# A four-layer graph network on eight cores: the graph attention's left term and leaky step in one ScalarE function, and a second pair of banks

## The chip, the cores and the metric

The kernel runs on all 8 cores of one Trainium2 chip. Sixteen graphs are spread over the cores, two on each, and the cores exchange nothing. The metric is the device time in microseconds of the slowest core. Below, "@0" and "@1" are the first and the second graph of a core.

## What is computed

Each graph has 512 nodes with 128 features and a 512x512 matrix of small whole numbers, `adj`. Four layers follow each other, and behind each stands a residual and a layer norm:

```python
x = _layernorm(x + L0(x, adj))   # attention of 8 heads over the neighbours, feed-forward, two norms inside
x = _layernorm(x + L1(x, adj))   # graph attention (GAT), below
x = _layernorm(x + L2(x, adj))   # one sum of neighbours and one product for each of 4 relations
x = _layernorm(x + L3(x, adj))   # two steps of root product + two neighbour means, each with elu
```

The second layer is the one whose arithmetic is rearranged:

```python
h = x @ W
el, er = h @ a_l, h @ a_r
e = leaky_relu(el[:, :, None] + er[:, None, :], 0.2)
e = where(adj > 0, e, NEG_BIG)
attn = softmax(e, axis=-1)
return attn @ h
```

## The kernel before, in words

The nodes of a graph lie on 128 partitions in four tiles; two tiles make a half, and most pieces exist once for each half. A piece of work has a name `role.what.number@graph`. The roles are `attn` (scores S, the shift's maximum M, transposed scores and exponential T, weighting V of the first layer), `mid` (from the first layer's output through its two norms to the end of the GAT layer) and `late` (the third and the fourth layer). Each of the five engines has one list of its pieces (`PE_PROGRAM`, `ACT_PROGRAM`, `DVE_PROGRAM`, `POOL_PROGRAM`, `SP_PROGRAM`, lines 75 to 176), and issues them in just that order; what a piece needs from another engine it waits for on a semaphore. The lists interleave the two graphs: while the first graph is in its middle and late part, the second is in its attention, then in its middle part. An engine that stands at a piece holds up all pieces behind it in its list.

**PSUM.** There are eight banks. `ring[0]` to `ring[2]` and the two banks `B` form the ring of five through which the score products go; `C_bank` collects the weighted values; `A_pair`, two banks `A[0]` and `A[1]`, is the working place of the middle part, one bank for each half, for both graphs in turn. So the second graph's middle part begins in `A` when the first one's has left it: `turn_ctx` of the second graph (the transposition of its context, line 706) waits until ScalarE has copied out all four GAT transpositions of the first (`gat_pT_in`). The second graph's GAT sums go into `C_bank` and `ring[2]`, its late part into `ring[0]`, `C_bank` and `ring[2]`.

**GAT.** For each of four tiles of rows n: TensorE leaves the right term er in `A_pair` (`gat_right`, line 751); VectorE adds the mask of missing edges and takes the row maximum in one step (`gat_max`, line 1209), into `big_b`; ScalarE adds the left term el as a bias (`score`, line 966, function Identity); VectorE makes the leaky step, max(0.2 e, e) (`leaky`, line 1234, 128x512); ScalarE takes the exponential with the negated maximum as bias, and its row sum (`gat_exp`, line 971); TensorE transposes (`gat_turn`, line 766); ScalarE copies to SBUF (`gat_turn`, line 975); TensorE sums (`gat_sum`, line 781); VectorE divides and adds the residual (`resid.6` and `resid.7`, line 1200), and the norm's statistics, moments, deviation and apply follow. The row maximum goes through the same arithmetic in `gat_top`, once for each half, on 128x2: three steps of VectorE in one piece, plus el (line 1227), leaky step (line 1229), negation into `gat_low` (line 1231).

**What else lies in these stretches.** On TensorE the second graph's weightings V (line 687), which wait for POOL's multiplication of the exponentials with the mask (line 1406, only for some of the heads), the transpositions of the middle part (line 556: `turn_back`, `turn_z`, `turn_y1`, all behind a VectorE step), the product `wo` (line 715) and the relation sums (line 804). On VectorE the relation masks (`rel_mask`, line 1255), the next-edge mask (`is_one`, line 1263), and the late part's root sum and `pre` sums. On ScalarE each norm's deviation is a logarithm and an exponential (lines 1029 and 1032). ScalarE loads one table of functions at the start (line 1049).

## Time and profile before

| what | us |
|---|---|
| median of 3 runs (185.26, 185.27, 201.2) | 185.27 |
| the profiled execution, device time | 185.32 |
| its span on core 5, the slowest | 183.5 |
| spans of the 8 cores | 182.4 to 183.5 |
| TensorE busy, core 5 | 161.8 |
| VectorE busy | 144.1 |
| ScalarE busy | 115.0 |
| GpSimd busy | 74.9 |

The run of 201.2 us was disturbed and plays no part. The span runs from the first to the last instruction of the core in the trace; the device time has 1.8 us more around it. Busy times are sums over the span; a matmul's duration overlaps with the next one's, so that "from start to start" is the pace at which they follow. The trace's engine names are PE (TensorE; PEld its weight loads), DVE (VectorE), ACT (ScalarE), POOL (GpSimd) and SP. An idle time stands in brackets, with the engine whose work ended it.

### The profile page before, as it was taken

What the parts mean: (1) busy time and instruction counts of PE and PEld (TensorE: products, weight loads), DVE (VectorE), ACT (ScalarE), POOL (GpSimd) and SP (SyncE); (2) the same over time, 40 slices, a digit from 0 to 9 for tenths busy, and PEclk for the clock granted to TensorE, in tenths of its full rate; (3) what the DMA queues carried; (4) which work ended last, traced back from release to release, by engine and by line L of the source; (5) the groups of instructions that cost most, each with busy time, mean ns of one, the idle gap of its engine ahead of it and who ended that gap; (6) DMA issues with size and microseconds to landing.
All of it is one profiled execution on the core that took longest, in us unless ns stands there. A gap on an engine that the chain in (4) does not pass through costs nothing. (4 is left out here: it accounts for less than half of the span.)

```text
span 183.5 us, 3126 instructions; the slowest of 8 cores (182.4 to 183.5 us)
## 1 busy us (share of the span) xinstructions
PE 161.8 (88%) x1004; PEld 99.5 (54%) x1004; DVE 144.1 (79%) x461; ACT 115.0 (63%) x269; POOL 74.9 (41%) x88
## 2 busy tenths in 40 slices
PE   7875998889999999999699997999589999979750
PEld 2232525435444464693234784887469995747540
DVE  4279979869999889989859798668888879355674
ACT  2262117977783778847699855776879964434732
POOL 5596003997999897783672002800000002000000
PEclk9998559999999999999999999999969999999996
DMA  6891939600000000000000000000000000100001
GB/s 115 78 175 37 150 80 264 254 0 0 2 5 0 2 0 4 0 0 0 0 5 0 0 2 4 0 0 4 2 0 0 0 4 0 57 0 2 4 0 57
DMA packets 2464, 5.99 MB, mean 33 GB/s; under 512 B 400, under 2 KB 912, under 8 KB 2192
## 3 DMA queue, kind: packets, MB, share of 16 engines
q0 software_dynamic: 720, 2.10, 8.3%
q1 hardware_dynamic: 1584, 3.43, 5.9%
...
q8 instruction: 8, 0.13, 0.3%
...
## 5 line engine op out<-in xcount | busy, mean ns | idle before, releaser
L1406 POOL TENSOR_TENSOR probs<-probs,allowed 128x512 f32<-128x512 f32 x40 | 47.2, 1214 | 21.6 <-ACT probs L931 21.0
L1132 DVE CUSTOM_DVE_ANT_0 ring<-ring,barred 128x512 f32<-128x512 f32 x42 | 28.7, 713 | 3.6 <-PE ring L639 3.3
L931 ACT ACTIVATE probs<-ring 128x512 f32<-128x512 f32 x37 | 20.7, 600 | 8.1 <-PE ring L672 5.5
L1132 DVE CUSTOM_DVE_ANT_0 B_bank<-B_bank,barred 128x512 f32<-128x512 f32 x22 | 15.2, 711 | 3.3 <-PE ring L639 1.7
L931 ACT ACTIVATE probs<-B_bank 128x512 f32<-128x512 f32 x27 | 15.5, 602 | 3.4 <-PE B_bank L672 1.8
L639 PE MATMUL ring<-k_pack,q_pack 64*128 64x512 f32 x42 | 15.2, 496 | 2.6 <-DVE maxima L1132 1.9
L687 PE MATMUL C_bank<-probs,values 128*32 128x512 f32 x128 | 16.6, 603 | 0.7 <-POOL probs L1406 0.7
L1431 POOL TENSOR_TENSOR skip<-state,rows 128x512 f32<-128x512 f32 x2 | 3.0, 1500 | 32.5 <-DVE state L1159 32.5
L1159 DVE TENSOR_SCALAR state<-state,moments,rstd 128x128 f32<-128x128 f32 x40 | 13.7, 388 | 1.8 <-ACT rstd L1032 1.5
L1029 ACT ACTIVATE log_var<-moments,eps_tile 128x2 f32<-128x2 f32 x24 | 7.0, 292 | 10.0 <-DVE moments L1148 9.9
L662 PE MATMUL ring<-q_pack,k_pack 64*128 64x512 f32 x37 | 12.4, 452 | 0.2 <-DVE maxima L1132 0.2
L1143 DVE BATCH_NORM_STATS2 stats<-state 128x6 f32<-128x128 f32 x48 | 11.3, 280 | 0.4
L1424 POOL TENSOR_TENSOR skip<-state,rows 128x256 f32<-128x256 f32 x4 | 3.8, 949 | 18.5 <-DVE state L1159 18.5
L639 PEld LDWEIGHTS ring<-k_pack,q_pack 64*128 64x128 f32 x42 | 6.2, 193 | 9.4 <-DVE maxima L1132 5.6
L666 PE MATMUL ring<-shift,hot 64*128 64x512 f32 x37 | 10.6, 394 | 0.0
L662 PE MATMUL B_bank<-q_pack,k_pack 64*128 64x512 f32 x27 | 9.8, 468 | 0.5 <-ACT shift L924 0.3
L639 PE MATMUL B_bank<-k_pack,q_pack 64*128 64x512 f32 x22 | 9.7, 530 | 0.2 <-DVE maxima L1132 0.2
L1132 DVE DVE_READ_ACCUMULATOR2_ANT maxima<- 128x1 f32 x64 | 9.0, 140 | 0.0
L666 PE MATMUL B_bank<-shift,hot 64*128 64x512 f32 x27 | 8.3, 390 | 0.0
L662 PEld LDWEIGHTS ring<-q_pack,k_pack 64*128 64x128 f32 x37 | 5.2, 184 | 5.3 <-issue 3.0
L1148 DVE BATCH_NORM_AGGREGATE moments<-stats 128x2 f32<-128x6 f32 x48 | 5.9, 163 | 2.1
L639 PEld LDWEIGHTS B_bank<-k_pack,q_pack 64*128 64x128 f32 x22 | 3.8, 201 | 6.7 <-DVE maxima L1132 3.7
...
## 6 DMA issues: line engine op xcount, KB each, us to landing
...
```

The source lines that it names most:

```text
L639: nc.tensor.matmul(bank_of(g, "S", i), pair_of(q_packs, g, h)[:, t * P:(t + 1) * P], pair_of(k_packs, g, h), start=True, stop=True, tile_p ...
L662: nc.tensor.matmul(bank, pair_of(k_packs, g, h)[:, kt * P:(kt + 1) * P], pair_of(q_packs, g, h), start=True, stop=False, tile_position=pla ...
L666: last = nc.tensor.matmul(bank, hot[at, half, :], shift[g][grp][at, :], start=False, stop=on_pool, tile_position=place_of(h))
L687: last = nc.tensor.matmul(C_bank[j * SLOT:(j + 1) * SLOT, :], values[g][:, kt, grp * GROUP + j, :], probs[n % 4][:, j, :], start=(kt == 0) ...
L931: nc.scalar.activation(probs[slot % 4][:, j, :], bank_of(g, "T", n), ACT.Exp, scale=SCALE).then_inc(exped, 1)
L1029: nc.scalar.activation(third(log_var[g][:, ts(h)]), moments[g][:, ts(h), 1:2], ACT.Ln, bias=eps_tile[:, :]).then_inc(log_ready[role], 1)
L1132: nc.vector.tensor_tensor_reduce(out=bank, in0=bank, in1=barred[g][:, t, :], scale=1.0, scalar=-3e38, op0=ALU.add, op1=ALU.max, accum_out= ...
L1143: last = nc.vector.bn_stats(stats[g][:, t, :], state[g][:, t, :])
L1148: last = nc.vector.bn_aggr(moments[g][:, t, :], stats[g][:, t, :])
L1159: last = nc.vector.tensor_scalar(rows_t, rows_t, moments[g][:, t, 0:1], rstd[g][:, t:t + 1], ALU.subtract, ALU.mult)
L1406: nc.gpsimd.tensor_tensor(probs[n % 4][:, j, :], probs[n % 4][:, j, :], allowed[:, n % TILES, :], ALU.mult).then_inc(masked, 1)
L1424: nc.gpsimd.tensor_tensor(half, state[g][:, ts(n), :], row("g1", PER_HALF), ALU.mult).then_inc(z_scaled, 1)
```

## The change

**The function.** ScalarE's `score` takes the function Prelu with the left term as bias and 0.2 as slope, in place of Identity; the eight `leaky` pieces of VectorE and their semaphore are gone, and the exponential waits for the score itself. `gat_top` is divided among two engines: VectorE adds el, ScalarE (a new piece, 128x2, Prelu) makes the leaky step, and VectorE's negation is a piece of its own, `gat_low`, which waits for it. VectorE has eight large and four small instructions fewer, ScalarE four small ones more.

**The banks.** `ring[0]` and `ring[2]` become one tensor of two neighbouring banks, `ring_pair`, and `ring[1]` is `ring_one`. The middle part of the second graph uses `ring_pair` as the first uses `A_pair`. Its GAT sums go into `C_bank` and `A[1]`, its late part into `A[0]`, `C_bank` and `A[1]`. So `turn_ctx@1` has no wait for the first graph's GAT copies any more; the second pair of feed-forward products of the second graph, which now uses `A`, has it instead. The relation masks have one semaphore for each graph.

**The lists.** All five are written anew. The diff, cut to what the prediction speaks of:

```diff
...
-    next.spread.3@1 attn.T.5@0 attn.S.14@0 attn.V.1@0 attn.S.15@0 attn.T.6@0 attn.T.7@0 attn.M.1@0 next.proj.2@1
+    attn.T.5@0 next.spread.3@1 attn.S.14@0 attn.T.6@0 attn.S.15@0 attn.T.7@0 attn.V.1@0 attn.M.1@0 next.proj.2@1
...
-    attn.S.31@1 late.is_one.0@0 late.rel_mask.1@0 mid.resid.2@0 mid.stats.2@0 mid.moments.2@0 mid.resid.3@0
...
+    attn.S.26@1 attn.S.27@1 mid.apply.1@0 attn.no_edge.0@0 late.rel_mask.1@0 attn.S.28@1 attn.S.29@1 attn.S.30@1
+    attn.S.31@1 mid.resid.2@0 mid.stats.2@0 late.is_one.0@0 mid.moments.2@0 mid.resid.3@0 mid.stats.3@0
...
-        OWN = 3
-        ring = [ctx.enter_context(nc.psum_tensor(f"ring{i}", [P, 512], F32))[:, :] for i in range(OWN)]
+        ring_pair = ctx.enter_context(nc.psum_tensor("ring_pair", [P, 2, 512], F32))
+        ring_one = ctx.enter_context(nc.psum_tensor("ring_one", [P, 512], F32))
+        ring = [ring_pair[:, 0, :], ring_one[:, :], ring_pair[:, 1, :]]
...
+        mid_pair = [A_pair, ring_pair]
+        M = [A, [ring[0], ring[2]]]
...
-        gat_bank = [B, [C_bank[:, :], ring[2]]]
-
-        late_bank = [[B[0], B[1], ring[1]], [ring[0], C_bank[:, :], ring[2]]]
+        gat_bank = [B, [C_bank[:, :], A[1]]]
+
+        late_bank = [[B[0], B[1], ring[1]], [A[0], C_bank[:, :], A[1]]]
...
-            return (ring[0], ring[2])[h] if g and pair else A[h]
+            return A[h] if g and pair else M[g][h]
...
                     pe.wait_ge(ctx_copied, g * 2 + 2)
-                    if g:
-                        pe.wait_ge(gat_pT_in, g * 4)
-                    else:
+                    if g == 0:
                         pe.wait_ge(gat_w_ready, 1)
...
-                    turn(A[h][:, RIGHT], state[g], h).then_inc(ctx_back[h], 1)
+                    turn(M[g][h][:, RIGHT], state[g], h).then_inc(ctx_back[h], 1)
...
                     elif g == 0:
                         pe.wait_ge(ff1_in[h], 1)
+                    else:
+                        pe.wait_ge(gat_pT_in, 4)
...
-                    nc.scalar.activation(big_b[g][:, n, :], big_b[g][:, n, :], ACT.Identity,
-                                         bias=el[g][:, n:n + 1]).then_inc(gat_score, 1)
+                    nc.scalar.activation(big_b[g][:, n, :], big_b[g][:, n, :], ACT.Prelu,
+                                         bias=el[g][:, n:n + 1], alpha=ALPHA).then_inc(gat_score, 1)
+                if what == "gat_top":
+                    act.wait_ge(gat_top_steps[n], g * 3 + 1)
+                    nc.scalar.activation(gat_top[g][:, ts(n)], gat_max[g][:, ts(n)], ACT.Prelu,
+                                         alpha=ALPHA).then_inc(gat_top_steps[n], 1)
                 if what == "gat_exp":
                     act.wait_ge(gat_top_steps[n // PER_HALF], g * 3 + 3)
-                    act.wait_ge(gat_leaky, g * 4 + (n + 1))
+                    act.wait_ge(gat_score, g * 4 + (n + 1))
...
                     nc.vector.tensor_tensor(m, m, el[g][:, ts(n)], ALU.add).then_inc(gat_top_steps[n], 1)
-                    dve.wait_ge(gat_top_steps[n], g * 3 + 1)
-                    nc.vector.scalar_tensor_tensor(top, m, ALPHA, m, ALU.mult, ALU.max).then_inc(gat_top_steps[n], 1)
+                if what == "gat_low":
                     dve.wait_ge(gat_top_steps[n], g * 3 + 2)
...
-                if what == "leaky":
-                    dve.wait_ge(gat_score, g * 4 + (n + 1))
-                    nc.vector.scalar_tensor_tensor(big_b[g][:, n, :], big_b[g][:, n, :], ALPHA, big_b[g][:, n, :],
-                                                   ALU.mult, ALU.max).then_inc(gat_leaky, 1)
...
```

The changed kernel's line numbers lie 3 to 7 above those of before. In the orders below `big_a<-A_pair` is ScalarE's copy of a GAT transposition, `ctx_T<-C_bank` the copy of the second graph's context, `codes1<-codes1` the next-edge mask and `probs2<-codes1`, `probs3<-codes1` relation masks of the second graph (in buffers of the exponentials), and a 0 or 1 behind a tile's name is its graph where the tile has one for each.

VectorE before, from the second half's row maximum of the first graph's GAT to the moments of its first half:

```order
L1227 TENSOR_TENSOR gat_max0<-gat_max0,el0 128x2
L1229 SCALAR_TENSOR_TENSOR gat_top0<-gat_max0 128x2
L1231 TENSOR_SCALAR gat_low0<-gat_top0 128x2
L1234 SCALAR_TENSOR_TENSOR big_b<-big_b 128x512
L1255 TENSOR_SCALAR probs2<-codes1 128x2048
L1200 SCALAR_TENSOR_TENSOR state0<-B_bank0,gat_inv0,state0 128x128 x2
L1143 BN_STATS stats0<-state0 128x6 x2
L1238 RECIPROCAL gat_inv0<-gat_total0 128x2
L1148 BN_AGGR moments0<-stats0 128x2 x2
```
VectorE after, at the same place:

```order
L1234 TENSOR_TENSOR gat_max0<-gat_max0,el0 128x2
L1237 TENSOR_SCALAR gat_low0<-gat_top0 128x2
L1266 TENSOR_SCALAR codes1<-codes1 128x4x512
L1258 TENSOR_SCALAR probs2<-codes1 128x2048
L1241 RECIPROCAL gat_inv0<-gat_total0 128x2
L1258 TENSOR_SCALAR probs2<-codes1 128x2048
L1258 TENSOR_SCALAR probs3<-codes1 128x2048
L1207 SCALAR_TENSOR_TENSOR state0<-B_bank0,gat_inv0,state0 128x128 x2
L1150 BN_STATS stats0<-state0 128x6 x2
L1241 RECIPROCAL gat_inv0<-gat_total0 128x2
L1155 BN_AGGR moments0<-stats0 128x2 x2
```
The leaky steps are gone, the negation stands right behind the maximum although ScalarE's step lies between them, and the next-edge mask and three relation masks stand between it and the residual `state0<-B_bank0,gat_inv0,state0` (`resid.6`).

ScalarE after, at the same place, from the first half's small activation to the exponentials of the second half:

```order
L973 ACTIVATE gat_top0<-gat_max0 128x2
L978 ACTIVATE big_b,gat_total0<-big_b,gat_low0 128x512 x2
L982 ACTIVATE big_a<-A_pair 128x512
L969 ACTIVATE big_b<-big_b,el0 128x512
L982 ACTIVATE big_a<-A_pair 128x512
L941 ACTIVATE ctx_T1<-C_bank 128x512
L973 ACTIVATE gat_top0<-gat_max0 128x2
L978 ACTIVATE big_b,gat_total0<-big_b,gat_low0 128x512 x2
```
The second half's small activation stands behind two copies of GAT transpositions, a score and the context copy.

TensorE before, from the second graph's last weightings to the first graph's last GAT sum:

```order
L687 MATMUL C_bank<-probs,values 32x512 x8
L766 MATMUL A_pair<-wts,big_b 128x128 x4
L687 MATMUL C_bank<-probs,values 32x512 x4
L766 MATMUL A_pair<-wts,big_b 128x128 x4
L781 MATMUL B_bank<-h_nat,big_a 128x128 x8
L766 MATMUL A_pair<-wts,big_b 128x128 x8
L781 MATMUL B_bank<-h_nat,big_a 128x128 x4
L706 MATMUL A_pair<-wts,ctx_T 128x128 x8
L781 MATMUL B_bank<-h_nat,big_a 128x128 x4
```
TensorE after, at the same place, up to the second graph's first `wo`:

```order
L690 MATMUL C_bank<-probs,values 32x512 x16
L769 MATMUL A_pair<-wts,big_b 128x128 x8
L784 MATMUL B_bank<-h_nat,big_a 128x128 x8
L707 MATMUL ring_pair<-wts,ctx_T 128x128 x4
L769 MATMUL A_pair<-wts,big_b 128x128 x4
L707 MATMUL ring_pair<-wts,ctx_T 128x128 x4
L769 MATMUL A_pair<-wts,big_b 128x128 x4
L784 MATMUL B_bank<-h_nat,big_a 128x128 x4
L559 MATMUL ring_pair<-wts,state 128x128 x2
L784 MATMUL B_bank<-h_nat,big_a 128x128 x4
L716 MATMUL ring_pair<-wts,turned 128x128 x2
```
The four last weightings come ahead of all GAT transpositions, the second graph's context transpositions are moved between the first graph's, now in `ring_pair`, and its `turn_back` (line 559) and `wo` (line 716) stand ahead of the relation sums.

VectorE before, at the second graph's GAT (`pre0` are the sums of the first graph's late part):

```order
L1234 SCALAR_TENSOR_TENSOR probs1<-probs1 128x512
L1227 TENSOR_TENSOR gat_max1<-gat_max1,el1 128x2
L1229 SCALAR_TENSOR_TENSOR gat_top1<-gat_max1 128x2
L1231 TENSOR_SCALAR gat_low1<-gat_top1 128x2
L1292 TENSOR_TENSOR pre0<-B_bank0,rows 128x512
L1299 SCALAR_TENSOR_TENSOR pre0<-B_bank1,deg_inv0,pre0 128x128 x2
L1234 SCALAR_TENSOR_TENSOR probs1<-probs1 128x512
L1299 SCALAR_TENSOR_TENSOR pre0<-ring1,deg_inv0,pre0 128x128 x2
```
VectorE after, at the same place:

```order
L1234 TENSOR_TENSOR gat_max1<-gat_max1,el1 128x2
L1237 TENSOR_SCALAR gat_low1<-gat_top1 128x2
L1295 TENSOR_TENSOR pre0<-B_bank0,rows 128x512
L1302 SCALAR_TENSOR_TENSOR pre0<-B_bank1,deg_inv0,pre0 128x128 x2
L1302 SCALAR_TENSOR_TENSOR pre0<-ring_one,deg_inv0,pre0 128x128 x2
L1241 RECIPROCAL gat_inv1<-gat_total1 128x2
L1309 SCALAR_TENSOR_TENSOR act_out0<-act_out0,pre0 128x256 x2
```
Both maxima and negations now stand ahead of the root sum (`pre0<-B_bank0,rows`) and the two `pre` sums, with no leaky step between.

## Rows read from the trace of the kernel before

**Rows 1.** page: busy time, share of the span, instructions by engine; TensorE in 40 slices, tenths

```profile
PE 161.8 (88%) x1004; PEld 99.5 (54%) x1004; DVE 144.1 (79%) x461; ACT 115.0 (63%) x269; POOL 74.9 (41%) x88
...
PE   7875998889999999999699997999589999979750
```

**Rows 2.** windows, core 5: us; busy (count) PE, PEld, DVE, ACT, POOL; PEclk; DMA

```profile
92.00:113.40 21.40, 20.28 (x146) 12.14 (x142) 17.77 (x59) 16.65 (x39) 4.58 (x4) 1.00 0.01 2
113.40:130.00 16.60, 16.56 (x110) 13.16 (x111) 11.90 (x46) 12.32 (x37) 5.09 (x5) 1.00 0.00 1
...
138.00:162.00 24.00, 24.00 (x184) 19.59 (x183) 17.07 (x63) 16.11 (x42) 1.27 (x1) 1.00 0.03 12
```

**Rows 3.** timeline of PE, core 5: start, us, line, count [idle before, releaser]

```profile
39.44 1.07 PE L687 MATMUL C_bank<-probs,values 128*32 128x512 f32 x8 [0.69 <-POOL probs L1406]
...
45.35 1.07 PE L687 MATMUL C_bank<-probs,values 128*32 128x512 f32 x8
...
90.42 0.95 PE L556 MATMUL A_pair<-wts,state 128*128 128x128 f32 x4 [1.34 <-DVE state L1159]
...
113.44 0.44 PE L556 MATMUL A_pair<-wts,state 128*128 128x128 f32 x2 [1.11 <-DVE state L1159]
...
131.35 0.70 PE L751 MATMUL A_pair<-turned,gat_right 128*128 128x256 f32 x2 [0.89 <-ACT turned L958]
133.32 0.69 PE L556 MATMUL B_bank<-wts,state 128*128 128x128 f32 x2 [1.27 <-DVE state L1159]
```

**Rows 4.** single lines: count, ns (least, median, most), first to last start

```profile
L1234 DVE SCALAR_TENSOR_TENSOR big_b<-big_b x4: 685/686/691, 98.0 to 103.7; 128x512 f32<-128x512 f32 x4
...
L1229 DVE SCALAR_TENSOR_TENSOR gat_top<-gat_max x4: 160/160/161, 97.8 to 139.7; 128x2 f32<-128x2 f32 x4
...
L1032 ACT ACTIVATE rstd<-log_var x24: 203/203/205, 70.0 to 180.6; 128x2 f32<-128x2 f32 x24
```

**Rows 5.** timeline of ACT, core 5, both graphs' GAT

```profile
101.50 0.60 ACT L975 ACTIVATE big_a<-A_pair 128x512 f32<-128x512 f32 x1
102.00 0.71 ACT L966 ACTIVATE big_b<-big_b,el 128x512 f32<-128x512 f32 x1
...
106.82 0.31 ACT L1029 ACTIVATE log_var<-moments,eps_tile 128x2 f32<-128x2 f32 x1
...
135.82 2.55 ACT L966 ACTIVATE probs<-probs,el 128x512 f32<-128x512 f32 x4
```

**Rows 6.** timeline of PE, core 5, first graph's GAT turns and after

```profile
101.40 1.06 PE L687 MATMUL C_bank<-probs,values 128*32 128x512 f32 x8
...
107.09 1.06 PE L706 MATMUL A_pair<-wts,ctx_T 128*128 128x128 f32 x8
107.99 1.06 PE L781 MATMUL B_bank<-h_nat,big_a 128*128 128x128 f32 x8
...
110.19 0.61 PE L715 MATMUL A_pair<-wts,turned 128*128 128x128 f32 x4
```

**Rows 7.** timeline of DVE, core 5, first graph's GAT residual, first graph's late sum

```profile
105.01 0.61 DVE L1200 SCALAR_TENSOR_TENSOR state<-B_bank,gat_inv,state 128x128 f32<-128x128 f32 x2
...
106.29 0.25 DVE L1148 BATCH_NORM_AGGREGATE moments<-stats 128x2 f32<-128x6 f32 x2
106.45 1.26 DVE L1255 TENSOR_SCALAR probs<-codes 128x2048 f16<-128x2048 bf16 x2
...
141.10 0.61 DVE L1299 SCALAR_TENSOR_TENSOR pre<-B_bank,deg_inv,pre 128x128 f32<-128x128 f32 x2 [0.43 <-PE B_bank L562]
```

**Rows 8.** timeline of POOL, core 5

```profile
30.38 14.47 POOL L1406 TENSOR_TENSOR probs<-probs,allowed 128x512 f32<-128x512 f32 x12 [13.47 <-ACT probs L931]
```

**Rows 9.** core 0, timeline of PE, then a window as in rows 2

```profile
88.26 0.95 PE L556 MATMUL A_pair<-wts,state 128*128 128x128 f32 x4 [1.32 <-DVE state L1159]
...
90.00:94.00 4.00, 3.84 (x13) 1.81 (x12) 1.01 (x3) 2.39 (x6) 3.21 (x3) 0.62 0.02 4
```

**Rows 10.** one line: ScalarE's table load

```profile
L1049 ACT ACT_TABLE_LOAD  x1: 1283/1283/1283, 1.2 to 1.2; - x1
```

190 lines of the change are left out of this document (95 added, 95 removed).

## The prediction

> **What bounds the kernel now.** I read the page first, for who is busy, then the windows by stage, then TensorE's own timeline for the places where it stands idle, and last the timelines of VectorE and ScalarE around them. In the page TensorE is busy for 88% of the span and from its tenth slice of 4.6 us to the 35th, about 41 to 160 us, the digits are nines in all but four slices (the 20th, 25th, 29th and 30th) [rows 1]. The windows say the same by stage: from 92.0 to 113.4 us TensorE works 20.28 of 21.40 us, from 113.4 to 130 us 16.56 of 16.60, from 138 to 162 us all 24.00 [rows 2]. So between about 40 and 160 us the time is TensorE's work plus its idle times, and work that another engine loses is worth only what it takes out of those. There are five that the change touches: 0.69 us before 39.44 (the first graph's weighting V.1, behind a mask of POOL), 1.34 before 90.42 and 1.11 before 113.44 (both behind a norm of VectorE), 0.89 before 131.35 and 1.27 before 133.32 [rows 3]. These are the four poor slices and one place ahead of them, and they add up to 5.30 us: no reordering of this stretch can gain more, but for what the clock adds.
>
> **The parametric relu.** It removes the eight leaky steps of VectorE, 8 x 0.69 = 5.5 us, and the four small ones of the row maximum, 4 x 0.16 = 0.64 us; ScalarE gets four small activations instead, for which the exponent of the deviation (128x2, 0.20 us each) is the nearest row, 4 x 0.20 = 0.8 us [rows 4]. The eight score activations stay and change their function. No row shows that function: its nearest row is the same instruction as Identity, 0.71 us, which I take; a floor is a plain copy of a bank, 0.60 [rows 5], a ceiling Identity and the leaky step one after the other, 0.71 + 0.69 = 1.40 [rows 4, 5]. At the ceiling ScalarE would have 8 x 0.69 = 5.5 us more, in stretches where it is busy 16.65 of 21.40 and 16.11 of 24.00 us [rows 2]. VectorE's saved time lies in the same stretches beside a TensorE that is full, so I count it as nothing by itself. What counts is the path: before, a chunk went score, leaky, exponential (ScalarE, VectorE, ScalarE); now a half's maximum goes VectorE, ScalarE, VectorE, and VectorE, which issues in order, stands at the negation (gat_low) until ScalarE comes to its small activation.
>
> Of ScalarE the Trainium skill (ScalarE: Activation LUTs, Rules for kernel authors) says that relu, max, add and multiply belong on VectorE. By the rows this rule hits only the four small steps, at 0.20 us in place of 0.16 [rows 4], since the eight large ones ride on an activation that is there anyway; by the rule alone the sum would be 4 x 0.04 = 0.2 us longer, by the rows nothing, as long as ScalarE has idle time.
>
> **The wait at gat_low, first graph.** TensorE now does the second graph's four last weightings ahead of the first graph's GAT turns; before, gat_turn.0 came ahead of the last one, V.7, which began at 101.40 and took 1.06 [rows 6]. Swapped, gat_turn.0 ends at 102.4, where V.7 ended. Behind it ScalarE has, in its new order, a copy (0.50 from start to start: 101.50 to 102.00), a score (0.64, a quarter of the 2.55 that four took), a copy (0.50), the context copy (0.50) [rows 5] and only then the small activation of the second half (0.20 [rows 4]): 102.4 + 2.3 = 104.7. VectorE waits there from about 101, does the negation (0.16, as gat_top [rows 4]) by 104.9, and has queued behind it the next-edge mask, three relation masks (0.6 each: two took 1.26 [rows 7]) and a reciprocal (0.16): 2.55 us, done by 107.4. Only then comes the residual of the first half (resid.6), which began at 105.01 [rows 7]: 2.4 us late. From its start to the end of the moments 106.29 + 0.25 - 105.01 = 1.53 us pass [rows 7], then the second graph's context step (a reciprocal and a product, about one leaky step, 0.7): its turn back is due on TensorE at 109.65. TensorE had turn_ctx at 107.09, for 0.9 us to the next start [rows 6]; in the new order the same work with the two context turns is done at 108.0, so it idles 1.6 us. After that the deviation (two small activations, 0.31 and 0.20), the last copy (0.5 [rows 4, 5]), gat_sum.3 (0.9, eight products like turn_ctx's) and wo.0 (0.5; four products took 0.61 [rows 6]) follow each other: from the moments' end at 108.95 to 111.35. Before, wo.0 ended at 110.8 [rows 6] and turn_z.0 began at 113.44 [rows 3], 2.6 us later; now the statistics of the first graph's other half (0.65, the 1.53 above less the residual and what overlaps) stand in between: 111.35 + 2.6 + 0.65 = 114.6, where it was 113.44. I take **+1.15 us**. The bounds are -1.1 (the new banks let TensorE start the second graph 2.3 us earlier, and the idle time before 113.44 goes) and +2.4 (VectorE's whole delay comes through).
>
> **The second graph's banks.** Its middle part no longer waits for the first graph's four GAT copies. TensorE did not stand at that wait: at 107.09 turn_ctx has no idle time ahead of it [rows 6]. What it gains is cover, and that is in the walk above. From turn_z.0 to the end of the relation sums TensorE has no idle time now (16.56 of 16.60 us from 113.4 to 130 [rows 2]) and the same work after, so a delay at turn_z.0 is carried to 130 us unchanged.
>
> **The reordering around it.** V.1 of the first graph goes behind two more score products and four shift products, which need no mask: the 0.69 us before 39.44 [rows 3] is filled. POOL's masks run from 30.38 for 14.47 us [rows 8] and V.2 waits for their end at 44.85; it began at 45.35 [rows 3], so 0.5 us of the 0.69 comes out there at least. I take **-0.6**, bounds -0.7 and 0. On VectorE two masks of the first graph change places with the last score maxima, in the chain of norms that ends at 90.42; as much leaves the chain as enters it: **0**, bounds -0.6 and +0.6, one mask (0.63 [rows 7]) either way. From 130 us on a near product goes ahead of gat_h and one norm half is finished earlier: **-0.4**, about a fifth of the 0.89 and 1.27 us there, since both end with a chain of norms that keeps its length; bounds -2.2 (both go) and 0.
>
> **The wait at gat_low, second graph.** Here the sums pre.1 and pre.0 of the first graph's late part are queued behind it. The scores run from 135.82 for 2.55 us [rows 5]; then one copy of half the size (0.3), the small activation and the negation (0.4), an exponential (0.71, the score's), three copies (1.0), the other exponential (0.71) and a copy (0.5) bring ScalarE to the second small activation at 142.0, and VectorE through the root sum (0.6) to pre.1 at 142.7, where it was 141.10 [rows 7]: 1.6 us late. TensorE covers about half with GAT turns and sums: **+0.8**, bounds 0 and +1.6.
>
> **Sum.** -0.6 + 0 + 1.15 - 0.4 + 0.8 = +0.95 us. The profiled execution took 185.32 us, 183.5 of it span; the median of the runs is 185.27, the same. 185.3 + 0.95 gives **186.2 us**. Within 2% of before (about what a measurement of this kernel tells from no change) is 181.6 to 189.0.
>
> **Rivals.**
> - The waits at gat_low are covered and the new order does what a schedule can: VectorE's -1.1 of the 113 us stretch and between -0.4 and -2.2 after 130 come out, and -0.6 at 39. For it: VectorE has 21.40 - 17.77 = 3.6 us of idle time from 92 to 113.4 [rows 2] and loses 2.7 us of leaky steps there. Against it: its work is late by order, not by amount. 185.3 - 0.6 - 1.1 - 1.3 = 182.3; with every idle time gone 185.3 - 5.30 = 180.0. Chance 0.28, of which 0.08 lies under 181.6.
> - It is slower by over 2%: the idle time of 1.6 us before the second graph's turn back lowers TensorE's clock. For it: on core 0 an idle time of 1.32 us before 88.26 is followed by a granted clock of 0.62 from 90 to 94 us, with 3.84 us of work in it [rows 9]: most of that stretch at the lower level, 1.2 GHz in place of 2.4, so that 3.84 x 0.38 = 1.5 us of work were lost. Against it: on this core 1.34 us before 90.42 are followed by a clock of 1.00 [rows 2, 3]. With VectorE's delay in full: 185.3 + 2.4 + 1.5 + 0.8 - 0.6 - 0.4 = 189.0, and with the upper 1.6 in the second graph 189.8. It decides from resid.6 at about 107.5 on. Chance 0.18, of which 0.12 over 189.0.
> - The change doesn't show: the waits are covered, the idle times stay where they are, as TensorE waits for norms and not for GAT. 185.3. Chance 0.14.
> - The function is not in the table that ScalarE loads once, so that loads come between it and the exponentials: 14 changes of table by the new order x 1.28 us, what the one load took [rows 10], 185.3 + 17.9 = 203. Against it: the changed program holds one load, as before. Chance 0.01.
>
> Of the last one the Trainium skill (ScalarE: Activation LUTs, Table sets) says that cheap functions stand in every set as filler. No run here shows it yet.
>
> **How the numbers follow.** My forecast, 184.5 to 188, has 0.39; the rivals the rest. The range goes from 182.0, below which 0.10 lies (the first rival's fast end), to 189.4, between the second's two prices, above which 0.10 lies with the table load. Faster by over 2%: 0.08; within: 0.79; slower: 0.13 (0.12 and the table load).
>
> **What would show it.** In the profile after: no idle time at V.1; VectorE idle ahead of both small negations, for 2 us and more; resid.6 about 2.4 us later after the second GAT sum than before; TensorE idle ahead of the second graph's first turn back; score activations of 0.71 us; one table load. I am wrong if VectorE's negation comes within 0.5 us of its maximum, if resid.6 follows its sum at once, or if the time leaves the range.

## The result, and the profile after

The changed kernel takes 188.01 and 188.58 us in the two runs that the comparison uses, and 193.1 and 193.5 in two that it leaves out, in which some cores took 190 to 192 us beside others of 184 to 187; the median of all four is 190.85. The kernel before took 185.26, 185.27 and 186.1 beside them. The ratio is 1.0148, with an interval of 1.0076 to 1.0221: slower by about 1.5%. The forecast was 186.2 with a range of 182.0 to 189.4; it had the sign and too little of the size.

The page of the profiled run (188.01 us, span 186.2 us on core 6), lines as in [rows 1]:

```profile
PE 161.9 (87%) x998; PEld 99.7 (54%) x1004; DVE 137.2 (74%) x449; ACT 115.6 (62%) x273; POOL 74.6 (40%) x88
...
PE   7886999899899999999799978999598899979750
```

TensorE works as long as before, 161.9 against 161.8 us; the span is longer by idle time. Its timeline on core 6, a row being the start, the duration, the line and in brackets the idle time ahead of it, with what ended it:

```profile
34.32 1.07 PE L690 MATMUL C_bank<-probs,values 128*32 128x512 f32 x8
...
47.27 0.49 PE L642 MATMUL ring_pair<-k_pack,q_pack 64*128 64x512 f32 x1 [1.05 <-DVE maxima L1139]
...
63.85 1.09 PE L707 MATMUL A_pair<-wts,ctx_T 128*128 128x128 f32 x8
...
92.75 1.13 PE L754 MATMUL A_pair<-turned,gat_right 128*128 128x256 f32 x4
...
109.40 0.44 PE L559 MATMUL ring_pair<-wts,state 128*128 128x128 f32 x2 [1.15 <-DVE state L1178]
...
114.88 0.44 PE L559 MATMUL ring_pair<-wts,state 128*128 128x128 f32 x2 [0.29 <-DVE state L1166]
...
116.08 1.03 PE L732 MATMUL ring_pair<-turned,wts 128*128 128x256 f32 x4
...
132.79 0.70 PE L754 MATMUL ring_pair<-turned,gat_right 128*128 128x256 f32 x2 [0.90 <-ACT turned L961]
134.73 0.44 PE L559 MATMUL B_bank<-wts,state 128*128 128x128 f32 x2 [1.24 <-DVE state L1166]
...
140.94 0.28 PE L836 MATMUL ring_one<-codes,part_hi 128*128 128x256 bf16 x1 [0.65 <-DVE part_lo L1281]
...
147.35 0.39 PE L861 MATMUL B_bank<-codes,big_b 128*128 128x256 bf16 x2 [0.62 <-ACT big_b L1021]
```

and further on:

```profile
167.61 0.44 PE L559 MATMUL A_pair<-wts,state 128*128 128x128 f32 x2 [1.26 <-DVE state L1166]
```

Six of these rows are places at which one can cut the time into stages: the first weighting (34.32), the first transposition of the first graph's context (63.85), its first GAT right term (92.75), the second graph's first feed-forward product (116.08), its first GAT right term (132.79) and the transposition ahead of its last layer (167.61). Against [rows 3] the idle time at V.1 is gone, but there is one of 1.05 us at 47.27, behind a score maximum; 1.11 before `turn_z` has become 0.29, but 1.15 stands before `turn_back` at 109.40; 0.90 and 1.24 after 131 are as they were; and two new ones stand behind it, 0.65 at 140.94 (near1, the late part's first sum of neighbours) and 0.62 at 147.35 (its second, behind the elu). The same cuts on all eight cores of both kernels give (us; the least and the most of the eight cores, and where they fall in two groups both):

| stage on TensorE | before | after |
|---|---|---|
| 1: first V to first context transposition | 28.6 on 5 cores, 29.8 on 3 | 29.5 on all |
| 2: to the first GAT right term | 28.75 (29.2 on 2) | 28.9 |
| 3: to the second graph's feed-forward | 22.2 (23.3 on 2) | 23.3 |
| 4: to its GAT right term | 16.7 | 16.7 |
| 5: to the transposition ahead of its last layer | 33.0 to 33.65 | 34.1 to 34.8 |
| 6: to TensorE's end | 11.8 | 11.8 |

So the time was lost in three places, about 1 us in each. What lies ahead of the first weighting is not in the table; it takes 32.9 to 35.3 us on the cores of before and 33.2 to 35.1 after, so that the time of the slowest core also hangs on which core began late. The two cores of before with 29.2 and 23.3 us had a lower clock from 90 us on ([rows 9] is one of them). In stage 5, too, the two values of a kernel are two clocks: from 132 to 140 us core 5 of the changed kernel had a granted clock of 1.00 and took 34.1 us, from 133 to 141 us core 6 had 0.79 and took 34.8.

VectorE's timeline on the same core, at the second half's negation of the first and of the second graph (the rows of [rows 7] are the same residual and the same sum):

```profile
104.67 0.17 DVE L1237 TENSOR_SCALAR gat_low<-gat_top 128x2 f32<-128x2 f32 x1 [3.32 <-ACT gat_top L973]
104.75 0.69 DVE L1266 TENSOR_SCALAR codes<-codes 128x2048 bf16<-128x2048 bf16 x1
...
107.23 0.60 DVE L1207 SCALAR_TENSOR_TENSOR state<-B_bank,gat_inv,state 128x128 f32<-128x128 f32 x2
...
143.72 0.17 DVE L1237 TENSOR_SCALAR gat_low<-gat_top 128x2 f32<-128x2 f32 x1 [2.77 <-ACT gat_top L973]
...
144.62 0.61 DVE L1302 SCALAR_TENSOR_TENSOR pre<-B_bank,deg_inv,pre 128x128 f32<-128x128 f32 x2
```

It stands for 3.32 and 2.77 us until ScalarE has made its small activation. From the right term to the residual (line 1207) it is 107.23 - 92.75 = 14.5 us, before 105.01 - 92.42 = 12.6; the 92.42 is the start of that row on core 5 before.

ScalarE's lines (count, least, median and most in ns):

```profile
L969 ACT ACTIVATE big_b<-big_b,el x4: 712/728/738, 94.8 to 102.9; 128x512 f32<-128x512 f32 x4
...
L973 ACT ACTIVATE gat_top<-gat_max x4: 195/207/250, 100.1 to 143.5; 128x2 f32<-128x2 f32 x4
...
L1056 ACT ACT_TABLE_LOAD  x1: 1283/1283/1283, 1.2 to 1.2; - x1
```

The parametric relu takes 0.73 us at the median where Identity took 0.71 [rows 5], the small one 0.21, and there is one table load. The Trainium skill (ScalarE: Activation LUTs, Table sets) says that cheap functions, with relu and identity among its examples, stand in every set as filler; the single load fits the parametric relu being one of them, which no run shows by itself.

### The profile page after: what moved, and what is told of

Read it like the earlier page. It is cut to its first block, busy times and chain, and to the rows that moved or that the text cites. A ratio compares the mean times of both kernels' runs of the same rounds, so it can differ in the third digit from the quotient of the medians.

```text
span 186.2 us, 3110 instructions; the slowest of 8 cores (184.3 to 186.2 us)
## 1 busy us (share of the span) xinstructions
PE 161.9 (87%) x998; PEld 99.7 (54%) x1004; DVE 137.2 (74%) x449; ACT 115.6 (62%) x273; POOL 74.6 (40%) x88
## 4 chain that ended last, share of the span: by engine, by line
PE 61%; DVE 20%; ACT 8%; issue 6%; DMA 3%; DVEq 0%; ACTq 0%
PE C_bank L690 6%; DMA x_turned<-xT 3%; DVE stats L1150 3%; PE A_pair L565 3%; PE ring_pair L642 3%; DVE state L1166 2%; PE B_bank L642 2%; PE A_pair L741 2%; PE ring_pair L741 2%; PE B_bank L665 2%; PE C_bank L815 2%; PE B_bank L815 2%; PE A_pair L732 2%; PE A_pair L807 2%; PE ring_pair L807 2%
## 5 line engine op out<-in xcount | busy, mean ns | idle before, releaser
L1409 POOL TENSOR_TENSOR probs<-probs,allowed 128x512 f32<-128x512 f32 x40 | 46.4, 1195 | 22.2 <-ACT probs L934 21.1
L1139 DVE CUSTOM_DVE_ANT_0 ring_pair<-ring_pair,barred 128x512 f32<-128x512 f32 x28 | 19.9, 715 | 2.9 <-PE ring_one L642 2.2
L934 ACT ACTIVATE probs<-B_bank 128x512 f32<-128x512 f32 x29 | 16.7, 602 | 4.8 <-remote 2.4
L934 ACT ACTIVATE probs<-ring_pair 128x512 f32<-128x512 f32 x25 | 14.9, 597 | 3.7 <-PE ring_pair L675 2.2
L1139 DVE CUSTOM_DVE_ANT_0 B_bank<-B_bank,barred 128x512 f32<-128x512 f32 x20 | 13.9, 709 | 2.7 <-PE ring_pair L642 1.6
L642 PE MATMUL ring_pair<-k_pack,q_pack 64*128 64x512 f32 x28 | 13.8, 497 | 1.9 <-DVE maxima L1139 1.2
L1427 POOL TENSOR_TENSOR skip<-state,rows 128x256 f32<-128x256 f32 x4 | 4.4, 1098 | 20.5 <-DVE state L1166 20.5
L1139 DVE CUSTOM_DVE_ANT_0 ring_one<-ring_one,barred 128x512 f32<-128x512 f32 x16 | 11.5, 721 | 0.8 <-PE ring_one L642 0.8
L665 PE MATMUL ring_pair<-q_pack,k_pack 64*128 64x512 f32 x25 | 11.4, 457 | 0.6 <-DVE maxima L1139 0.4
L669 PE MATMUL ring_pair<-shift,hot 64*128 64x512 f32 x25 | 9.8, 391 | 0.0
L642 PEld LDWEIGHTS ring_pair<-k_pack,q_pack 64*128 64x128 f32 x28 | 5.4, 194 | 7.8 <-DVE maxima L1139 4.0
L642 PE MATMUL ring_one<-k_pack,q_pack 64*128 64x512 f32 x16 | 7.6, 475 | 0.3 <-DVE maxima L1139 0.2
```

What stands on the lines that cost most here:

```text
L642: nc.tensor.matmul(bank_of(g, "S", i), pair_of(q_packs, g, h)[:, t * P:(t + 1) * P], pair_of(k_packs, g, h), start=True, stop=True, tile_p ...
L665: nc.tensor.matmul(bank, pair_of(k_packs, g, h)[:, kt * P:(kt + 1) * P], pair_of(q_packs, g, h), start=True, stop=False, tile_position=pla ...
L669: last = nc.tensor.matmul(bank, hot[at, half, :], shift[g][grp][at, :], start=False, stop=on_pool, tile_position=place_of(h))
L934: nc.scalar.activation(probs[slot % 4][:, j, :], bank_of(g, "T", n), ACT.Exp, scale=SCALE).then_inc(exped, 1)
L1139: nc.vector.tensor_tensor_reduce(out=bank, in0=bank, in1=barred[g][:, t, :], scale=1.0, scalar=-3e38, op0=ALU.add, op1=ALU.max, accum_out= ...
L1409: nc.gpsimd.tensor_tensor(probs[n % 4][:, j, :], probs[n % 4][:, j, :], allowed[:, n % TILES, :], ALU.mult).then_inc(masked, 1)
```

## The experiments

Two theories stood against each other for stages 3 and 5. W: VectorE, which issues in order, stands at the negation, and what is queued behind it makes the path late. T: TensorE's new order or the new banks do it. For stage 1, which the prediction had the wrong way, theory M came out of the traces: the second graph's mask on VectorE (three steps, before at lines 1094, 1098 and 1104) and GpSimd's multiplications with the mask (line 1406) hold each other up, so that it matters where in GpSimd's row they fall. Stages are numbered as in the table; device time is that of the slowest core, so that one late core hides what seven gain, and the stages of all cores say more than it. A ratio is to the kernel before as it ran beside the experiment, with a median of 186.1 or 186.2 us.

**masks_ahead.** VectorE's list of the changed kernel:

```diff
-mid.gat_top.1@0 mid.gat_low.1@0 late.is_one.0@1 late.rel_mask.0@1 mid.gat_inv.0@0 late.rel_mask.1@1 late.rel_mask.2@1
+mid.gat_top.1@0 late.is_one.0@1 late.rel_mask.0@1 mid.gat_inv.0@0 late.rel_mask.1@1 late.rel_mask.2@1 mid.gat_low.1@0
```

> Changed kernel with VectorE's next-edge mask, three relation masks and reciprocal moved ahead of the second small negation (gat_low.1 of the first graph). Theory W (VectorE, issuing in order, stands at the negation, and what is queued behind it makes resid.6 late): the wait of 3.32 us is filled with 2.55 us of masks, and the stretch from the first graph's first gat_right to the second graph's first feed-forward product goes from 23.33 us back to 22.2; device time about 1.1 us less than the changed kernel's 188.0 to 188.6, so about 187.2. Rival T (TensorE's new order, all weightings ahead of the GAT turns and the new banks, makes the second graph late): that stretch stays at 23.3 and the time at 188.3.

Stage 3 fell to 21.7 us on all cores, 0.5 below before: the new lists with their banks do win something there, which the wait had used up. VectorE on core 2:

```profile
103.48 0.17 DVE L1237 TENSOR_SCALAR gat_low<-gat_top 128x2 f32<-128x2 f32 x1 [0.80 <-ACT gat_top L973]
104.19 0.61 DVE L1207 SCALAR_TENSOR_TENSOR state<-B_bank,gat_inv,state 128x128 f32<-128x128 f32 x2 [0.54 <-PE B_bank L784]
```

The wait is 0.80 in place of 3.32, and the residual now waits for TensorE, not for VectorE. That is W; T is refuted for this stage. The device time does not show it (ratio 1.0219, 1.0155 to 1.0284), because stage 1 took 33.2, 34.2 and 34.4 us on three cores, to which M comes below.

**sums_ahead.** Also VectorE's list:

```diff
-mid.gat_low.0@1 late.low.1@0 mid.gat_top.1@1 mid.gat_low.1@1 late.root.0@0 late.pre.1@0 late.pre.0@0
+late.low.1@0 mid.gat_low.0@1 mid.gat_top.1@1 late.root.0@0 late.pre.1@0 late.pre.0@0 mid.gat_low.1@1
```

> Changed kernel with VectorE's root sum and the two pre sums of the first graph moved ahead of the second graph's gat_low.1, and the low part (late.low.1) ahead of gat_low.0. Theory W: the idle times of TensorE at 0.65 us (near1, behind the low part) and 0.62 us (near2, behind the elu chain) go, and the stretch from the second graph's first gat_right to the first transposition ahead of its last layer goes from 34.1 us (34.8 on cores with a lower clock there) to 33.0 (33.7); device time about 187.2. Rival T (the new TensorE order of near products and GAT turns makes it longer): stays at 34.1 and 34.8, 188.3.

A miss: stage 5 became 34.5 (35.2), 0.4 longer. The idle time at near1 is gone, but ScalarE (first row, core 2) now stands at the third exponential until the negation has come behind the sums, and TensorE waits for ScalarE at the GAT transpositions:

```profile
143.60 0.72 ACT L978 ACTIVATE probs<-probs,gat_low 128x512 f32<-128x512 f32 x1 [1.11 <-DVE gat_low L1237]
```

```profile
140.81 0.63 PE L769 MATMUL ring_pair<-wts,probs 128*128 128x128 f32 x4 [0.66 <-ACT h_nat L965]
...
144.47 0.66 PE L769 MATMUL ring_pair<-wts,probs 128*128 128x128 f32 x4 [0.81 <-ACT probs L978]
```

Filling a wait helps only where nobody waits for the one who waits; here ScalarE does. The experiment did not tell W from T. (Ratio 1.0385, 1.0305 to 1.0465; three cores over 33 us in stage 1.)

**tops_early.** ScalarE's list of the changed kernel, the cause of the wait rather than what fills it:

```diff
-mid.gat_exp.0@0 mid.gat_exp.1@0 mid.gat_turn.0@0 mid.score.3@0 mid.gat_turn.1@0 attn.C.1@1 mid.gat_top.1@0
+mid.gat_exp.0@0 mid.gat_exp.1@0 mid.gat_top.1@0 mid.gat_turn.0@0 mid.score.3@0 mid.gat_turn.1@0 attn.C.1@1
...
-mid.gat_exp.0@1 mid.h.0@1 late.near.0@0 late.near.1@0 mid.gat_exp.1@1 mid.gat_turn.0@1 mid.gat_top.1@1
+mid.gat_exp.0@1 mid.gat_top.1@1 mid.h.0@1 late.near.0@0 late.near.1@0 mid.gat_exp.1@1 mid.gat_turn.0@1
```

> Changed kernel with ScalarE's second small activation moved forward in ScalarE's list in both graphs (behind the second exponential in the first graph, behind the first exponential in the second graph); VectorE's list as it is. It shortens the wait itself in place of filling it. Theory W: the waits at gat_low.1 shrink from 3.3 and 2.8 us to under 1 us, both stretches win most of their 1.1 us (the first down to 22.3, the second to 33.3 or 34.0), device time about 186.3. Rival T: the waits shrink all the same, but both stretches stay at 23.3 and 34.1; 188.3.

Stage 3 fell to 21.5 us on all cores, stage 5 to 33.4 (34.1 on cores with the lower clock): 1.8 and 0.7 us won, as W says. VectorE on core 3, both graphs:

```profile
103.01 0.17 DVE L1237 TENSOR_SCALAR gat_low<-gat_top 128x2 f32<-128x2 f32 x1 [0.90 <-ACT gat_top L973]
...
106.13 0.61 DVE L1207 SCALAR_TENSOR_TENSOR state<-B_bank,gat_inv,state 128x128 f32<-128x128 f32 x2 [0.48 <-PE B_bank L784]
...
139.71 0.17 DVE L1237 TENSOR_SCALAR gat_low<-gat_top 128x2 f32<-128x2 f32 x1 [0.58 <-ACT gat_top L973]
...
141.65 0.61 DVE L1302 SCALAR_TENSOR_TENSOR pre<-B_bank,deg_inv,pre 128x128 f32<-128x128 f32 x2 [1.14 <-PE B_bank L565]
```

The waits are 0.90 and 0.58, and what stands behind them is now held up by TensorE. Stage 5 keeps 0.4 us over before, of which this row of TensorE is the visible part, near1 behind the low part that stands behind the first negation:

```profile
139.12 0.28 PE L836 MATMUL ring_one<-codes,part_hi 128*128 128x256 bf16 x1 [0.65 <-DVE part_lo L1281]
```

The device time did not show it (ratio 1.0165, 1.0086 to 1.0244): two cores took 34.3 and 34.4 us in stage 1.

**function_alone.** The kernel before, its banks and its other pieces in their order, with the function: Prelu on ScalarE, no `leaky`, both small activations ahead of the first exponential, the negations behind them (and `low.1@0` behind both row maxima).

```diff
-mid.h.1@0 mid.h.0@0 mid.gat_exp.0@0
+mid.h.1@0 mid.h.0@0 mid.gat_top.0@0 mid.gat_top.1@0 mid.gat_exp.0@0
...
-mid.el.1@0 mid.gat_top.0@0 mid.leaky.0@0 attn.no_edge.0@1 mid.leaky.1@0 late.is_one.0@1 mid.leaky.2@0 mid.gat_inv.0@0
+mid.el.1@0 mid.gat_top.0@0 mid.gat_top.1@0 attn.no_edge.0@1 mid.gat_low.0@0 mid.gat_low.1@0 late.is_one.0@1 mid.gat_inv.0@0
```

> Kernel before with the parametric relu alone: score as Prelu, no leaky steps, the row maximum's step as small ScalarE activations, both ahead of the first exponential; negations behind them; banks and all else as before. Theory W: VectorE's 5.5 us lie beside a full TensorE, and without a long wait at the negations nothing is lost either: the same as before within 0.5 us, 185.3, both stretches 22.2 and 33.0 (or 33.7). Rival P (the function itself costs, by a slower activation or by table loads): score activations over 0.75 us or more than one load, and several us more. Rival G (leaky on VectorE was on the path): 1 to 2 us faster.

The ratio is 1.0039 (0.9999 to 1.0078). Stage 3 is 22.2 as before on the cores with the full clock, stage 5 is 33.4 on most. Three rows of TensorE go with the 0.4 us there, the first and second of function_alone (core 2), the third of before on its core 2, which has the same clock in this stage:

```profile
136.47 1.16 PE L756 MATMUL A_pair<-wts,turned 128*128 128x128 f32 x8 [0.70 <-DVE gat_max L1213]
...
139.25 0.66 PE L766 MATMUL A_pair<-wts,probs 128*128 128x128 f32 x4 [0.31 <-ACT probs L975]
```

```profile
136.80 1.16 PE L756 MATMUL A_pair<-wts,turned 128*128 128x128 f32 x8 [0.70 <-DVE gat_max L1209]
```

The 0.70 us behind a row maximum stand in before as well; new are the 0.31 behind an exponential of ScalarE, and 0.13 at the transposition ahead of the two, 1.40 us of idle time in place of 1.27. So eight VectorE steps of 0.69 us less win nothing, which refutes G, and the function costs nothing by itself (score activations of 0.71 us, one table load), which refutes P; the trip of the row maximum to ScalarE costs 0.4 us in stage 5 where it is done as early as here.

**banks_alone.** The kernel before with `ring_pair`, `M` and the moved wait, lists and function as before (the diff's hunks on banks alone).

> Kernel before with the banks of the changed one alone: lists, function and leaky steps as before. Theory W: no wait on that semaphore ended last, so nothing changes: 22.2 us from the first gat_right to the feed-forward product, 33.0 or 33.7 in the late stretch, 28.6 or 29.8 in the early one, device time as before within 0.5 us. Rival B (pairs of neighbouring banks or the new places of the second graph's sums cost something, or the score ring loses banks earlier): a stretch longer by 0.5 us or more.

Nothing changes: ratio 0.9994 (0.9947 to 1.0041), stages 1 to 5 as before. The wait that the change takes away ended nothing.

**v1_late** and **early_back.** One piece moved in the kernel before, and the early lists of before put into the changed kernel:

```diff
-attn.S.14@0 attn.V.1@0 attn.S.15@0 attn.T.6@0 attn.T.7@0 attn.M.1@0
+attn.S.14@0 attn.S.15@0 attn.T.6@0 attn.T.7@0 attn.V.1@0 attn.M.1@0
```

> Kernel before with one move: V.1 of the first graph stands behind the shift products T.6 and T.7 on TensorE, as in the changed kernel. Theory M (the second graph's mask on VectorE and the mask multiplications on GpSimd hold each other up, and how much depends on where they meet): the idle time of 0.69 us at V.1 goes, but the stretch from the first V to the first context transposition is not shorter than 28.6 us; it comes to about 29.5 on most cores, with 33 to 34 on single cores, where TensorE then stands for 3 us and its clock falls. Theory of the prediction (the idle time is won): 27.9 to 28.0 us, device time 0.6 us less.

> Changed kernel with the lists of TensorE, ScalarE and VectorE as before up to the first graph's attention (TensorE up to M.1, ScalarE up to T.18, VectorE up to the allowed mask). Theory M: the stretch from the first V to the first context transposition is 28.6 or 29.8 us as before, no core over 30, so device time at or under 188 in every execution. Rival (single cores over 33 us come from the chip or from the banks): some cores over 33 us here as well.

For v1_late both expectations missed. Stage 1 was 28.6 to 28.9 on all eight cores: not the 27.9 of the prediction, and not M's 29.5 or 33, though not under 28.6 either. The device time is lower than before, 0.9948 (0.9922 to 0.9975), which fits that no core has 29.8. early_back gave 28.6 on five cores and 29.8 on three, as before and as M said, and no core over 30; two of its four runs, at 188.1 and 189.3 us, lie over the 188 that M had set. Its ratio is 1.011 (1.0054 to 1.0167), with stages 3 and 5 as in the changed kernel. So the early lists make stage 1 what it is, but not V.1 alone.

**pool_short.** The changed kernel with GpSimd's multiplication cut to 64 of 512 columns; it leaves out the mask of the other columns.

```diff
-nc.gpsimd.tensor_tensor(probs[n % 4][:, j, :], probs[n % 4][:, j, :], allowed[:, n % TILES, :],
+nc.gpsimd.tensor_tensor(probs[n % 4][:, j, 0:64], probs[n % 4][:, j, 0:64], allowed[:, n % TILES, 0:64],
```

> Changed kernel in which GpSimd multiplies only 64 of 512 columns of each exponential with the mask, so the other columns of six and four heads' tiles stay unmasked. Theory M: the second graph's mask on VectorE takes about 2.1 us (0.7, 0.7 and 0.6) on all cores in place of 5.0 or 7.3, the idle time of 1.05 us at 47 goes, and the stretch from the first V to the first context transposition is 28.0 us or less on all cores. Rival R (the score ring or the order of VectorE's maxima makes the idle time): the mask still takes 5 us or the idle time stays.

The mask took 2.54 us on all eight cores (the first step longer than expected), the idle time of 1.05 us at 47 is gone on all of them, and stage 1 is 28.0. VectorE's three steps, first before on core 5 (stage 1: 28.6) and on core 3 (29.8), then the changed kernel on core 6 (29.5), masks_ahead on core 6 (34.4) and pool_short on core 0 (28.0):

```profile
42.39 1.44 DVE L1094 TENSOR_TENSOR barred<-codes 128x2048 bf16<-128x2048 bf16 x1
43.87 1.53 DVE L1098 TENSOR_SCALAR barred<-barred 128x2048 bf16<-128x2048 bf16 x1
45.43 0.63 DVE L1104 TENSOR_TENSOR barred<-barred,not_self 128x128 bf16<-128x128 bf16 x4
```

```profile
40.76 2.57 DVE L1094 TENSOR_TENSOR barred<-codes 128x2048 bf16<-128x2048 bf16 x1
43.36 0.69 DVE L1098 TENSOR_SCALAR barred<-barred 128x2048 bf16<-128x2048 bf16 x1
44.09 1.60 DVE L1104 TENSOR_TENSOR barred<-barred,not_self 128x128 bf16<-128x128 bf16 x4
```

```profile
41.16 1.88 DVE L1101 TENSOR_TENSOR barred<-codes 128x2048 bf16<-128x2048 bf16 x1
43.08 1.54 DVE L1105 TENSOR_SCALAR barred<-barred 128x2048 bf16<-128x2048 bf16 x1
44.65 1.60 DVE L1111 TENSOR_TENSOR barred<-barred,not_self 128x128 bf16<-128x128 bf16 x4
```

```profile
41.82 3.01 DVE L1101 TENSOR_TENSOR barred<-codes 128x2048 bf16<-128x2048 bf16 x1
44.87 0.69 DVE L1105 TENSOR_SCALAR barred<-barred 128x2048 bf16<-128x2048 bf16 x1
45.59 3.55 DVE L1111 TENSOR_TENSOR barred<-barred,not_self 128x128 bf16<-128x128 bf16 x4
```

```profile
40.30 1.22 DVE L1101 TENSOR_TENSOR barred<-codes 128x2048 bf16<-128x2048 bf16 x1
41.55 0.69 DVE L1105 TENSOR_SCALAR barred<-barred 128x2048 bf16<-128x2048 bf16 x1
42.28 0.63 DVE L1111 TENSOR_TENSOR barred<-barred,not_self 128x128 bf16<-128x128 bf16 x4
```

The same three instructions take 3.6, 4.9, 5.0, 7.25 and 2.5 us, and stage 1 follows them, nearly in order (v1_late has 4.2 to 4.8 us and 28.6 to 28.9). GpSimd beside the changed kernel's steps (core 6; 8.87 us are seven multiplications, 4.57 four), then its next run on core 5 of before and on core 6 of masks_ahead:

```profile
35.19 8.87 POOL L1409 TENSOR_TENSOR probs<-probs,allowed 128x512 f32<-128x512 f32 x7
44.95 4.57 POOL L1409 TENSOR_TENSOR probs<-probs,allowed 128x512 f32<-128x512 f32 x4 [0.89 <-ACT probs L934]
```

```profile
46.02 4.57 POOL L1406 TENSOR_TENSOR probs<-probs,allowed 128x512 f32<-128x512 f32 x4 [1.17 <-ACT probs L931]
```

```profile
45.62 4.55 POOL L1409 TENSOR_TENSOR probs<-probs,allowed 128x512 f32<-128x512 f32 x4 [1.87 <-ACT probs L934]
```

One multiplication is 4.57 / 4 = 1.14 us; four small steps take 0.63 us where GpSimd is idle and 1.60 or 3.55 where it works. R is refuted, since nothing but GpSimd's share changed. The Trainium skill (SBUF — State Buffer, Summary: rules for kernel authors) says that of a VectorE instruction with two inputs in SBUF and a GpSimd instruction that reads SBUF, the second one to issue waits until the first is done. The four small steps agree: they take 0.97 us more in one case and three times that, 2.92, in the other, near one and three multiplications. The middle step, with one input, is longer on some cores too (1.53 us for 0.69), so two inputs are not the whole cause.

How many small steps are held goes by their lead over GpSimd's next run: 0.59 us on core 5 of before (45.43 and 46.02) and none is held, 0.30 in the changed kernel (44.65 and 44.95) and one is, 0.03 in masks_ahead (45.59 and 45.62) and three are. On all 64 cores of the eight kernels with either the whole early lists of before or those of the change, the lead is one of these three, within 0.06 us, and goes with the same number. So 0.3 us less of lead costs 2 us more.

Stage 2 fell as well, from 28.9 to 27.2 us on all cores. Most of that is the 1.2 us for which TensorE stood ahead of the first graph's turn_y1 (1.34 before 90.42 in before [rows 3]); it is gone. Two VectorE steps on the way to it (lines 1200 and 1166) took 1.52 and 2.37 us in the changed kernel (core 6) and 1.52 and 2.32 in before (core 5; lines 1193 and 1159), with a run of GpSimd's multiplications beginning beside the first, and 0.66 and 1.29 here. So, by the same lengths, one of the five idle times on which the prediction built is GpSimd's doing too.

What the longest case costs is seen on TensorE of masks_ahead, core 6, and in its windows (us, then busy time of PE, PEld, DVE, ACT and POOL, and the granted clock):

```profile
50.17 0.79 PE L642 MATMUL ring_pair<-k_pack,q_pack 64*128 64x512 f32 x1 [3.27 <-DVE maxima L1139]
```

```profile
44.00:48.00 4.00, 2.90 (x21) 1.12 (x19) 3.93 (x6) 2.77 (x5) 2.38 (x3) 1.00 0.00 0
48.00:52.00 4.00, 1.82 (x6) 1.39 (x7) 3.79 (x11) 0.00 (x0) 2.18 (x2) 0.65 0.00 0
52.00:56.00 4.00, 4.00 (x19) 1.36 (x18) 1.91 (x8) 1.53 (x4) 1.47 (x2) 0.50 0.03 8
```

TensorE stands for 3.27 us, until VectorE's maxima free a score bank, and the granted clock falls before it starts again (0.61 from 49 to 50 us): it is 0.65 from 48 to 52 us, then 0.50, the lower of its two levels (1.2 GHz). The stage takes 34.4 us in place of 29.5. The idle time of 1.05 us on core 6 of the changed kernel was not followed by a lower clock, and its stage took 29.5. A mask of 7.25 us stood on 8 of the 32 cores of the four kernels with the changed early lists (none in the changed kernel's profiled run, 3, 3 and 2 in the three experiments), and a stage 1 over 33 us on just these; on the 72 cores of nine kernels with early lists of before, or of before with one to three pieces moved, there was none over 29.9. The cores of 190 to 192 us named under the result fit this. They are cores 1, 3, 5 and 7 in one run and 3, 4 and 5 in the other, with mean granted clocks of 0.930 to 0.948; in sums_ahead the cores with the long mask took 189.5 to 191.1 us at 0.945 to 0.947. If so, the change costs more than 1.5%; but those runs were not profiled, and it is not shown.

**copy_late** and **max_late.** v1_late with one, then two more moves of the changed early lists, to find the one that sets the place:

```diff
-next.spread.3@1 attn.T.5@0
+attn.T.5@0 next.spread.3@1
...
-attn.T.11@0 next.spread.3@1 attn.T.12@0 attn.T.13@0
+attn.T.11@0 attn.T.12@0 attn.T.13@0 next.spread.3@1
...
-attn.T.14@0 attn.M.1@0 attn.T.15@0 attn.T.16@0 next.proj.2@1
+attn.T.14@0 attn.T.15@0 attn.M.1@0 next.proj.2@1 attn.T.16@0
```

> Kernel before with V.1 late as in v1_late, and the spread of the second graph (spread.3) one place later on TensorE and two exponentials later on ScalarE, as in the changed kernel. Theory M says that what else the early lists move sets where the mask meets GpSimd's multiplications: the early stretch becomes 29.5 us as in the changed kernel, with a mask of 5.0 us on VectorE (28.6 to 28.9, and 4.2 us, in v1_late). If it stays at 28.6 to 28.9, this move is not the one, and it is another of the early lists (the maximum M.1 and proj.2 on ScalarE, or S.2 on VectorE).

> copy_late with the shift's maximum M.1 and the projection proj.2 of ScalarE behind the exponential T.15, as in the changed kernel. If this move sets where the mask meets GpSimd's multiplications: the early stretch becomes 29.5 us and VectorE's mask 5.0 us as in the changed kernel. If not: 28.6 to 28.9 us and 4.4 to 4.7 us as in copy_late, and the cause is among the two left (T.6 ahead of S.15 on TensorE, S.2 ahead of bmax.1 on VectorE).

Stage 1 was 28.7 to 28.9 in copy_late (mask 4.4 to 4.7 us) and 28.6 in max_late (mask 4.4). Neither is the move. What is left is a transposed score (T.6 ahead of S.15), two score maxima on VectorE (S.2 ahead of `bmax.1`, S.3 ahead of `bdiag.1`), or all together; that stays open.

**mended** and **mended_norm.** The changed kernel with tops_early, `late.low.1@0` ahead of `mid.gat_top.0@1` on VectorE, and the early lists of v1_late; then also VectorE's list from `next.allowed.0@0` to `mid.el.0@0` as before.

> Changed kernel with three edits: ScalarE's second small activation early in both graphs (as in tops_early), VectorE's low part ahead of the second graph's first maximum, and the early lists of before with V.1 behind T.6 and T.7 (as in v1_late). If the stages add up: 28.7 us from the first V to the first context transposition, 28.9 to the first gat_right, 21.5 to the feed-forward product, and under 33.4 in the late stretch (32.7 if the 0.65 us at near1 goes and nothing takes its place; on cores with a lower clock 0.7 more). From the first V to the end 140.4 to 141.1 us where before had 141.0 to 143.0: 1 us or more faster than before, about 184.5. If the gains don't add up (a later wait takes them): 185 to 186.

> The same with VectorE's list from the first graph's context to its GAT as in before (relation mask and is_one masks at their old places). The stretch from the first context transposition to the first gat_right was 28.75 before and 28.9 in the changed kernel: if VectorE's masks there make the difference, it is 28.75 here, all else as in the run before; if TensorE's order there does, it stays at 28.9.

Stages 1 to 3 add up as expected (28.6 to 28.9, 28.9, 21.5 us). Stage 5 is 33.3 (33.95 to 34.1 at the lower clock): the 0.65 us at near1 went, and a wait for ScalarE's copy took its place (core 3):

```profile
138.61 0.63 PE L769 MATMUL ring_pair<-wts,probs 128*128 128x128 f32 x4 [0.75 <-ACT h_nat L965]
```

The ratios to the kernel before are 0.9934 (0.9906 to 0.9962) and 0.9908 (0.9873 to 0.9942): both are under 1 by their intervals, and faster than the changed kernel. In mended_norm stage 2 stayed at 28.9, so the 0.15 us there do not come from VectorE's masks; TensorE's order is left, and ScalarE's, which is new there too.

## Why the prediction held, and where it did not

The time lay in its range and on the side that it forecast, about 2 us above the value that it gave; the two runs of 193 us lie above the range. By its own terms, against the stages:

| step of the prediction | forecast | measured |
|---|---|---|
| idle time at V.1 (stage 1) | -0.6 | +0.95 on five cores, -0.3 on three |
| order of norms (stage 2) | 0 | +0.15 |
| gat_low, first graph (stage 3) | +1.15 | +1.1 |
| second graph's banks | 0 alone | 0 |
| stage 5: reordering -0.4, gat_low of the second graph +0.8 | +0.4 | +1.1 |

- **V.1: the step that failed.** "The 0.69 us before 39.44 is filled": it is, and still stage 1 is longer on most cores. The bound of 0 above was wrong as well. The prediction treated the first stage as a list of TensorE's idle times, and did not ask what else in it has no fixed length. On core 5 of before VectorE was busy for 24.90 us of the stage's 28.56, and for 3.95 of the 4 us from 41.11 on, where the mask lies: there a place filled on TensorE need not be time won. VectorE's mask of the second graph varied between 3.6 and 4.9 us already before, from core to core, and only core 5, which had the short one, was read. v1_late and pool_short show it: filled idle time alone wins nothing against the 28.6 us, and without GpSimd's collisions the stage is 28.0. Which of the new early lists' moves makes 5.0 us of it stays open.
- **gat_low, first graph.** The walk held at nearly each place: VectorE's wait, ScalarE's step behind two copies, a score and the context copy, the residual 1.9 us late (forecast 2.4), TensorE idle 1.15 us before the turn back (1.6), the second graph's path 1.1 us late (1.15). masks_ahead and tops_early show that it is the wait: 0.80 and 0.90 us of it left, and stage 3 at 21.7 and 21.5 us. They also show two terms under the +1.1: the wait cost 1.65 and 1.8 us, and the new lists won 0.5 and 0.7 against the 22.2 of before (TensorE's 1.11 us ahead of turn_z became 0.29; banks_alone and function_alone stay at 22.2). The prediction set 2.4 us of delay against 1.25 of cover; both were too large, and that the difference came out right is in part luck.
- **gat_low, second graph.** The mechanism was right and its size too small. The walk followed pre.1 alone, and let TensorE cover half of it. In the trace the two waits show at two places, at near1 (0.65) and at the elu chain (0.62); the low part behind the *first* negation was not priced. tops_early wins 0.7 of the 1.1 us; function_alone has 0.4 us more in this stage too, without the long wait, though at other rows. The reordering's -0.4 is not to be seen where it was put: 0.90 and 1.24 us after 131 are as they were. It came at `gat_h`, ahead of which a near product now stands: TensorE waited 0.70 us there for the row maximum on core 2 of before, and 0.18 on core 5 after, both at the full clock.
- **The function** took 0.73 us for 0.71 and one table load, as forecast. Eight fewer steps on VectorE won nothing (function_alone).
- **The clock rival** was placed at resid.6, where the idle time came to 1.15 us and the clock held. The clock did fall, in stage 1 of masks_ahead, sums_ahead and tops_early, at idle times of 3.25 to 3.28 us on eight single cores, a place that no rival of the prediction had.
